# Graph attention, edge path: three of eight weightings per group on VectorE instead of two

## The edit

Tile 4 of each group moves from ScalarE's list to VectorE's. VectorE's one operation then covers tiles 2, 3 and 4 (128 x 1536 elements), ScalarE weights five tiles in 40 operations instead of six in 48, and every wait that counts ScalarE's tiles follows `NA`. VectorE's operation waits until TensorE has summed tile 4 of the group before, instead of tile 3; the order of the work on each engine stays otherwise as it was.

```diff
-            DVE_TILES, ACT_TILES = (2, 3), (0, 1, 4, 5, 6, 7)
+            DVE_TILES, ACT_TILES = (2, 3, 4), (0, 1, 5, 6, 7)
             NA = len(ACT_TILES)
```

## The computation

```python
q = (h @ Wq).reshape(n, H, DK); k = (h @ Wk).reshape(n, H, DK); v = (h @ Wv).reshape(n, H, DK)
e = jnp.einsum('ehd,ehd->eh', k[src], q[dst]) / np.sqrt(DK).astype(np.float32)
m = jax.ops.segment_max(e, dst, num_segments=n)
ex = jnp.exp(e - m[dst])
z = jax.ops.segment_sum(ex, dst, num_segments=n)
attn = ex / z[dst]
a = jax.ops.segment_sum(attn[:, :, None] * v[src], dst, num_segments=n)
o = a.reshape(n, DM) @ Wo
x = _layernorm(h + o, ln1_g, ln1_b)
f = jax.nn.relu(x @ W1 + b1) @ W2 + b2
return _layernorm(x + f, ln2_g, ln2_b)      # then _layernorm(x + this) outside
```

## Baseline

| | |
|---|---|
| median of 3 runs | 2501.77 us (2499.52 to 2503.52) |
| profiled execution | 2504.59 us, span 2502.8 us |
| mean granted TensorE clock | 0.966 |
| busy: TensorE, VectorE, ScalarE, GpSimd | 2210.7, 2127.2, 1693.7, 1469.2 us |
| gathers `kv` on the software queue, issue to landing | 840, median 12.1 us |
| VectorE's weightings in the trace | 105, started 531.8 to 1911.0 us |

### Its profile

The page is one execution under the profiler, slowest core; times in us unless marked ns, Lnnn a source line. Parts: engine busy times, 40 slices in busy tenths (PEclk is TensorE's granted clock), DMA queues, the critical chain, the costliest instruction groups (busy, mean ns, idle before and its releaser), DMA issues. The chain is left out here.

```text
span 2502.8 us, 39723 instructions
## 1 busy us (share of the span) xinstructions
PE 2210.7 (88%) x7912; PEld 1311.0 (52%) x7912; DVE 2127.2 (85%) x3713; ACT 1693.7 (68%) x6154; POOL 1469.2 (59%) x1428
## 2 busy tenths in 40 slices
PE   3999999779999999998999998999996669999995
PEld 2887888645445444444454444444453335555553
DVE  6998777679999999999999999999995657777775
ACT  1333333259999999999999999999997014555554
POOL 2111111177676767776776766776772158888886
PEclk9999999979999999999999999999998579999998
DMA  5554555499999999999999999999995144444442
GB/s 146 185 182 176 194 183 189 163 345 392 373 371 361 371 362 382 364 368 352 374 378 369 364 361 373 364 372 369 362 381 167 52 128 135 144 147 146 142 141 80
DMA packets 250366, 676.39 MB, mean 270 GB/s; under 512 B 36794, under 2 KB 66791, under 8 KB 250239
## 3 DMA queue, kind: packets, MB, share of 16 engines
q0 software_dynamic: 145488, 498.99, 53.9%
q1 hardware_dynamic: 104751, 176.24, 21.1%
HBM read 589.98 MB, written 111.37 MB: 280 GB/s over the span
## 5 line engine op out<-in xcount | busy, mean ns | idle before, releaser
L1035 ACT ACTIVATE wv<-kv,zm 128x64 f32<-128x64 f32 x5040 | 1225.2, 338 | 11.9
L994 POOL DMA_INDIRECT kv<-kv_rows,idx x840 | 884.8, 1053 | 368.6 <-issue 224.5
L1115 PE MATMUL twin<-wv,pick 128*128 128x512 f32 x1260 | 645.7, 621 | 87.2 <-ACT wv L1035 82.7
L1172 DVE TENSOR_TENSOR prod<-kv,twin 128x1024 f32<-128x1024 f32 x420 | 509.4, 1213 | 65.0 <-DMA kv<-kv_rows,idx 48.9
L1188 DVE TENSOR_REDUCE score<-prod 128x16 f32<-128x1024 f32 x420 | 508.7, 1211 | 10.9
L1085 PE MATMUL twin<-q_pair,expand 128*128 128x512 f32 x840 | 406.8, 484 | 31.4 <-DMA q_pair<-q_pairs,idx 23.9
L1115 PEld LDWEIGHTS twin<-wv,pick 128*128 128x128 f32 x1260 | 211.7, 189 | 308.8 <-ACT wv L1035 212.3
L1086 PE MATMUL twin<-q_pair,expand 128*128 128x512 f32 x840 | 335.2, 399 | 0.0
L564 POOL DMA_INDIRECT row_of<-starts_rows,tile_i x49 | 49.0, 1001 | 401.7 <-DVE tile_f L485 401.7
L1085 PEld LDWEIGHTS twin<-q_pair,expand 128*128 128x128 f32 x840 | 161.3, 192 | 139.8 <-issue 120.5
L1115 PE MATMUL twin<-wv_dve_tiles,pick 128*128 128x512 f32 x420 | 217.4, 600 | 0.0
(11 more groups left out here) (236 smaller groups left out, 3400.7 us busy)
## 6 DMA issues: line engine op xcount, KB each, us to landing
parts<-part_sb SPq DMA_DIRECT2D x105, 264.0 KB, 6.1
kv_rows<-kv_out SPq DMA_DIRECT2D x49, 512.0 KB, 2.6
q_pairs<-q_split SPq DMA_DIRECT2D x49, 512.0 KB, 3.8
key_b<-key_rows SPq DMA_DIRECT2D x105, 128.0 KB, 7.7
kv<-kv_rows,idx POOLq DMA_INDIRECT x840, 12.1
xt<-in_x_dram SPq DMA_DIRECT2D x49, 256.0 KB, 3.5
q_rows<-q_out SPq DMA_DIRECT2D x49, 256.0 KB, 2.6
x_one<-in_x_dram SPq DMA_DIRECT2D x49, 256.0 KB
```

The lines of the kernel that those rows point to most:

```text
L994: g.indirect_dma_start(out=kv[a.slot][:, n, :], out_offset=None, in_=kv_rows[:, :], in_offset=bass.IndirectOffsetOnAxis(ap=idx[a.slot][:, ...
L1035: last = act.activation(wv[n][:, cols], kv[b.slot][:, n, DM + h * DK:DM + (h + 1) * DK], ACT.Copy, scale=zm[b.slot][:, n, h:h + 1])
L1115: pe.matmul(SUMS[b.half][:, :], pick[b.half][:, n, :], wv[n][:, :], start=n == 0, stop=n == GT - 1).then_inc(sums_done, 1)
L1172: v.tensor_tensor(out=prod[q % 2][:, :].rearrange("p (t d) -> p t d", t=2), in0=kv[c.slot][:, 2 * q:2 * q + 2, 0:DM], in1=EXPANDED[q % 2][ ...
```

## Timing with the edit

Change in run time: -0.29%.

With the third tile on VectorE the kernel takes 2496.46 us (median of 11 runs, 2494.87 to 2498.68) against 2503.89 us before (11 runs, 2499.52 to 2508.22): a ratio of 0.9971, 95% interval 0.9962 to 0.9981. It became 7.4 us faster, 0.29%.

What follows compares the result with a forecast made beforehand. VectorE was taken as the limit: 12.56 + 0.60 us of work plus 0.31 us idle gives 13.47 us a group, 0.14 us more, about 15 us over 105 groups: 2516 us, range 2496 to 2540, slower at 0.60.

Steps and rivals of the forecast that it cites:

- The 1.93 us of ScalarE's work a group: ScalarE in the edge path: eight operations fewer per group, priced from forty operations in 9.65 us, take off about 1.93 us.
- the idle time that was to stay on VectorE: VectorE per group: 0.31 us idle was to remain, about half the wait for gathers and a little of the rest.
- the third tile's price: VectorE's operation takes 1216 ns for two tiles; a third was estimated to add 0.60 us per group.
- VectorE becomes the limit, and ScalarE and TensorE's waits are relieved: Edge path: VectorE limits with 13.16 us of work a group; ScalarE gains slack, TensorE's 70.8 us wait for tiles shrinks.
- The transfers are already full, so earlier issue can only smooth arrivals: DMA engines in the edge path, 98% busy: gathers held back 122.5 us start earlier, but that only smooths arrivals.
- A group takes 13.33 us now: Edge path before the change: 90 weightings on VectorE in 1200 us, 13.33 us a group, 12.56 busy and 0.77 idle.
- The other side, waits that come from ScalarE's late release all but vanish and VectorE runs at 99%: 2498 us: Rival for VectorE: 13.16 / 0.99 = 13.29 us a group, 4 us less in all; faster was given 0.18.

## Review

### Why the prediction was wrong

The main cause of the measured 7.4 us: with 40 instead of 48 operations a group, ScalarE's loop no longer stops for about 2.6 us at the end of each turn of six groups (39.3 us in 15 gaps in 1200 us). Those stops made ScalarE release gather buffers and deliver weighted rows late, and VectorE waited for gathers and for TensorE. GpSimd's longest wait for ScalarE before a gather was 3.8 us with the stops and is 1.1 us without.

Three runs show it. With the added work on VectorE but ScalarE's 48 operations, and so the gaps, the kernel took 2511.21 us, slower than before. With the changed kernel's 40 operations, some made wider so that ScalarE was as busy as before, it took 2497.04 us, like the change. And the old kernel with ScalarE's time nearly kept in 40 operations, nothing added to VectorE, took 2457.35 us. The 1.93 us of ScalarE's work a group that the change takes away is worth nothing measurable beside three tiles on VectorE (2497.04 against 2496.46 us).

The missing stop decides the sign, but it is not all that makes the added 55.9 us of work cheap. With the stops still there the added work cost only 7.4 us: it fell into VectorE's idle time, and the waits for gathers were gone in that run too. What was left of the waits were 10.4 us in 1200 us for TensorE, and these go with the stops.

That the gap is the loading of instructions is read from the trace, some five packets on the instruction queue a turn with it (77 for 15 gaps) and, without it, none between 700 and 1800 us; no run moved the code alone. A change of ScalarE's functions at the loop's end is ruled out, as the kernels with 40 operations use the same two functions, exponential and copy, without a gap. The Trainium skill, "Runtime: NRT & Kernel Launch", section "Instruction fetch mechanics", says that a taken branch to code outside the two pages held forces a fetch before execution goes on; the gap of 2.73 us at a loop's end agrees.

The step that failed is the idle time that was to stay on VectorE, 0.31 us a group, on the ground that the transfers were full: 0.17 us was left, and the transfers could move more. With the third tile's price, put too high, it makes up the miss: 15 us slower forecast, 7.4 us faster measured.

Point by point:

- *VectorE becomes the limit, and ScalarE and TensorE's waits are relieved.* Right. VectorE went from 94.25% to 98.76% busy between 1400 and 1500 us, and waits on nothing but short hand-overs. From 600 to 1800 us TensorE's wait for ScalarE's tiles fell from 70.8 to 57.8 us, and that of the gathers from 122.5 to 76.4 us.
- *The transfers are already full, so earlier issue can only smooth arrivals.* Wrong, and the step that misled the rest. Their share was 98% at 361 GB/s, but with the weighting of one tile a group left out on both engines they moved 387 GB/s, at a time of 2441.16 us. The kernel before had itself moved 390 GB/s between 550 and 600 us. A busy share near 100% told nothing of a reached rate.
- *About half of the wait for gathers stays, 0.31 us idle a group.* Wrong: the waits for gathers went from 35.5 us in 1200 us to zero. VectorE is idle 15.2 us in 1200 us (it is busy 1184.78 us), 0.17 us a group of 13.20. Over 105 groups the difference is 15 us of the miss.
- *The third tile adds 0.60 us.* Mis-sized: 1748 - 1216 = 532 ns. Half of the two-tile operation, 608 ns, counts half of a part that does not grow with the columns, some 152 ns here (1216 - 2 x 532); 7 us over 105 groups.
- *A group takes 13.33 us now.* Mis-sized, from 90 operations counted in 1200 us. From first to last start it is 1379.2 / 104 = 13.26 us. It mattered little, as VectorE's work was taken as 94.25% of the same figure: with 13.26 us the sum is 12.50 + 0.60 + 0.31 = 13.41 us, 0.15 us above the base instead of 0.14 us.
- *The other side, waits that come from ScalarE's late release all but vanish and VectorE runs at 99%: 2498 us.* That is what happened, at 98.7% and 2496.46 us. It was put aside because the fullest stretch had reached only 98.3%, which was hardly an argument against 98.7%. It did not name the stop that made ScalarE late: the row that decides, ScalarE's idle time before its copy of indices, once in six groups, stands nowhere in the prediction. That the measured time lies inside the range from 2496 us, by half a microsecond, is owed to the room left for this way and to luck, not to the sum.

### What to carry to other kernels

An engine at 94% with an idle gap that comes back at a fixed count of steps, at the first instruction of its loop, deserves a look at the instruction queue's packets before its work is moved to another engine: here fewer, longer operations in place of many short ones, at about the same busy time, were worth 47.8 us, and the move of a tile only 7.4 us. The run of the 47.8 us leaves out the weights by head of two tiles, so it prices the stop, with at most 10.5 us from a slightly quicker ScalarE, and is no finished kernel. Before a transfer share near 100% is called the limit, see whether any stretch or run moved more: here 361 GB/s at 98% became 387 GB/s. And price a longer operation by its slope, not by its mean per element: the third tile cost 0.53 us and not 0.60 us.

### What was not expected of the hardware

- ScalarE's loop of 48 weightings a group, six groups a turn, loads about five instruction packets a turn (77 packets, 0.63 MB in 1200 us) and stops 2.4 to 2.8 us at its end; with 40 weightings a group there was no such packet between 700 and 1800 us, and no stop. That the stop is the loading is read from the trace alone.
- The time from issue to landing of a gather fell from a median of 12.4 us to 6.2 us between 600 and 1800 us, at 369 and 372 GB/s: nearly the same rate in half the time. With 40 wider operations on ScalarE and nothing added to VectorE it was 11.3 us at 383 GB/s. A long landing time alone therefore does not tell that transfers are the limit.
